# Storing expert results by halves of a tile, and casting one expert's weights on load instead of ahead

**Profiler page.** How to read it: one execution, slowest core, us unless ns; L and a number is a source line. 1 busy time by engine, 2 the same in 40 slices (tenths; PEclk the granted TensorE clock), 3 DMA queues, 4 the chain that set the end, 5 groups by cost and what they waited for, 6 DMA issues and landing times. The chain is left out here.

```text
span 1982.3 us, 30133 instructions; the slowest of 8 cores (1948.0 to 1982.3 us)
## 1 busy us (share of the span) xinstructions
PE 1632.0 (82%) x10079; PEld 825.0 (42%) x10254; DVE 647.4 (33%) x1282; ACT 751.0 (38%) x1564; POOL 564.5 (28%) x590
## 2 busy tenths in 40 slices
PE   1687899999999953679989997779849999987887
PEld 0333444444444422345555553433314444443443
DVE  4273212212221234455554344375311222211221
ACT  2512232223323212277776666511213433433332
POOL 3103211221222223144543334001013434253342
PEclk9997999999999976899999997899879999998999
DMA  9997998999899978479997899995999888689763
GB/s 248 223 133 131 209 201 235 180 213 214 235 194 213 202 199 201 117 122 147 153 142 99 98 103 196 159 120 90 170 254 262 216 223 209 191 153 216 154 122 50
DMA packets 95804, 346.68 MB, mean 175 GB/s; under 512 B 20445, under 2 KB 20701, under 8 KB 91284
## 3 DMA queue, kind: packets, MB, share of 16 engines
q0 software_dynamic: 70080, 215.88, 67.4%
q1 hardware_dynamic: 23364, 119.93, 18.2%
q10 hardware_dynamic: 2192, 8.65, 1.5%
HBM read 415.30 MB, written 146.53 MB: 283 GB/s over the span
## 5 line engine op out<-in xcount | busy, mean ns | idle before, releaser
L579 PE MATMUL bk<-m,m 128*128 128x512 bf16 (+1 forms) x2076 | 443.6, 371 | 36.4 <-issue 12.8
L597 PE MATMUL bk<-m,m 128*128 128x512 bf16 x1778 | 423.4, 387 | 28.2 <-DVE m L1066 24.4
L579 PEld LDWEIGHTS bk<-m,m 128*128 128x128 bf16 x2112 | 198.8, 99 | 270.4 <-issue 58.7
L1156 POOL DMA_INDIRECT m<-zd,m x135 | 142.2, 1053 | 516.1 <-issue 196.6
L597 PEld LDWEIGHTS bk<-m,m 128*128 128x128 bf16 x1840 | 177.7, 99 | 227.2 <-issue 45.7
L733 ACT ACTIVATE m<-bk,m 128x512 bf16<-128x512 f32 (+1 forms) x264 | 172.1, 658 | 248.0 <-PE bk L579 245.4
L1069 DVE TENSOR_SCALAR m<-bk,m 128x512 f32<-128x512 f32 x150 | 108.9, 749 | 441.6 <-PE bk L597 438.7
L805 ACT COPY m<-bk 128x1024 bf16<-128x1024 bf16 x135 | 136.2, 1010 | 136.8 <-PE bk L707 136.8
L353 POOL DMA_DIRECT2D m<-eW x144 | 79.7, 575 | 300.7 <-PE bk L579 163.0
L1799 POOL TENSOR_TENSOR m<-m,m 128x768 bf16<-128x768 bf16 x64 | 104.9, 1640 | 209.0 <-DVE m L1776 209.0
L1527 PE MATMUL bk<-m,m 128*128 128x256 bf16 (+1 forms) x1088 | 136.9, 283 | 29.7 <-ACT m L1663 14.3
(11 more groups left out here) (162 smaller groups left out, 1542.4 us busy)
## 6 DMA issues: line engine op xcount, KB each, us to landing
m<-eW POOLq DMA_DIRECT2D x128, 512.0 KB, 16.1
m<-wb SPq DMA_DIRECT2D x32, 2048.0 KB, 13.3
wb<-eW POOLq DMA_DIRECT2D x72, 512.0 KB, 11.5
Yd<-m SPq DMA_DIRECT2D x60, 512.0 KB
wb<-eW POOLq DMA_DIRECT2D x8, 2048.0 KB, 65.7
m<-x ACTq DMA_DIRECT2D x4, 2048.0 KB, 22.5
zd<-m SPq DMA_DIRECT2D x32, 256.0 KB, 14.5
out<-m SPq DMA_DIRECT2D x16, 512.0 KB, 31.3
```

The source lines that it names most:

```text
L579: mm = pe.matmul(bank[2 + n % 2][:, 0:w], wt[:, c, dh * P:(dh + 1) * P], XT[:, c, 0:w] if subs[i][2] == 4 else XT5[:, c, :], start=(c == 0 ...
L597: mm = pe.matmul(ybank[q % 3], H[:, c, b * P:b * P + P], wt[:, c, 512 * n:512 * n + 512], start=(c == 0), stop=(c == DC - 1))
L1156: g.indirect_dma_start(xrow[h], None, zd, bass.IndirectOffsetOnAxis(ap=idx[:, b0 + b:b0 + b + 1], axis=0), bounds_check=last_row, oob_is_e ...
```

**Old kernel.**

- median of 3 runs: 2004.4 us (1988.26 to 2056.86)
- profiled execution, its time: 1983.95 us
- span of its slowest core (of 1948.0 to 1982.3): 1982.3 us
- TensorE matmul busy: 1632.0 us (82%)
- VectorE / ScalarE / GpSimd busy: 647.4 / 751.0 / 564.5 us
- HBM read / written: 415.30 / 146.53 MB
- packets of the HBM and gather traffic: 95804, 346.68 MB

**Computes.**

```python
def ffn(x):                       # mixture of 15 experts and a shared one
    shared = relu(xt @ sW1 + sb1) @ sW2 + sb2
    probs = softmax(xt @ router_W + router_b)
    top_p, top_i = top_k(probs, 3)
    cw = zeros((n, 15)).at[arange(n)[:, None], top_i].set(top_p)
    h = relu(einsum('nd,edh->neh', xt, eW1) + eb1)
    ye = einsum('neh,ehd->ned', h, eW2) + eb2
    return shared + einsum('ned,ne->nd', ye, cw)

x = x + 0.5 * ffn(layernorm(x))   # layer 1, 1024 x 1024 weights, fp32
x = x + attn(layernorm(x))        # layer 2, 16 heads, window of 64
x = x + 0.5 * ffn(layernorm(x))   # layer 3, the same weights as layer 1
```

**Change tried.** Two things. In layer 1 each 128x512 half of a result tile has a store and a semaphore of its own, and VectorE waits, before it evicts a half, for the store of that half of the buffer only. In layer 3 expert 8 moves from `CONV_M` to `DIRECT`: its two conversions behind the first gathers fall away, SyncE no longer loads it from `wb`, and GpSimd loads it with a cast in the rounds of experts 5 (first matrix) and 6 (second).

```diff
-CONV_1, CONV_A, CONV_3, DIRECT = (12,), (0, 1, 2, 3, 5, 6, 7, 9, 13), (10,), (11, 14)
-CONV_M = (4, 8)
+CONV_1, CONV_A, CONV_3, DIRECT = (12,), (0, 1, 2, 3, 5, 6, 7, 9, 13), (10,), (8, 11, 14)
+CONV_M = (4,)
...
-        yst = [sig(f"y_stored{i}") for i in range(2)]
+        yst = [[sig(f"y_stored{i}_{n}") for n in range(2)] for i in range(2)]
...
-                        if yb >= nys:
-                            done = yst if load_x else ost
-                            v.wait_ge(*done[yb % nys].at((ps, yb - nys)))
+                        if not load_x and yb >= nys:
+                            v.wait_ge(*ost[yb % nys].at((ps, yb - nys)))
                         for n in range(2):
+                            if load_x and yb >= nys:
+                                v.wait_ge(*yst[yb % nys][n].at((ps, yb - nys)))
                             q = yseq[it + (n,)]
...
-                        sy.wait_ge(*yev.at((ps, yseq[("m2", i, b, 1)])))
-                        sy.dma_start(Yd[P * (b0 + b):P * (b0 + b + 1), :],
-                                     yt[yb % nys]).then_inc(*yst[yb % nys].up((ps, yb), 16))
+                        for n in range(2):
+                            sy.wait_ge(*yev.at((ps, yseq[("m2", i, b, n)])))
+                            sy.dma_start(Yd[P * (b0 + b):P * (b0 + b + 1), 512 * n:512 * n + 512],
+                                         yt[yb % nys][:, 512 * n:512 * n + 512]
+                                         ).then_inc(*yst[yb % nys][n].up((ps, yb), 16))
                 for yb in (len(ybn) - 2, len(ybn) - 1):
-                    sy.wait_ge(*yst[yb % nys].at((ps, yb)))
+                    for n in range(2):
+                        sy.wait_ge(*yst[yb % nys][n].at((ps, yb)))
```

**Outcome.** The kernel now needs 1.0% less time.

| | before | after |
|---|---|---|
| median, 4 runs each | 2001.56 us | 1973.32 us |
| ratio (95% interval) | | 0.9899 (0.9869 to 0.9928) |
| span of the slowest core in the profiled execution | 1982.3 us | 1971.9 us |

The change is 1.0% faster, some 20 us (0.0101 x 2001.56). The medians stand 28 us apart because each set holds disturbed runs, which the ratio leaves out. The profile before is of core 2 and the profile after of core 1, each the slowest of its execution.

A forecast was written before the change was run, and what follows sets the result against it. It took TensorE to set the pace in layer 1, and in layer 3 to wait for gathers queued behind conversions. Gains of 14 + 30 less 12 gave 32 us off 2004.4, so 1972 us, range 1944 to 2002.

The forecast's parts named there:

- The first wait of layer 3: Layer 3, second expert's gathers: with half the queued conversions gone they come some 30 us sooner, gaining about 30 us.
- The cast load of expert 8: Layer 3, rounds 5 and 6: loading expert 8 with a cast in eight pieces between gathers and scatters costs 12 us.
- The halved stores: Layer 1: first halves leave one eviction earlier, gaining 12 to 16 us of TensorE's 24.4 us wait for evictions.
- The rival that would have made the kernel slower: Layer 3: cast loads hold up several rounds for 45 us, giving about 2029 us; slower by over 2% had chance 0.08.

**Why the prediction was right in layer 3 and wrong in layer 1.**

The main cause of the measured gain is that expert 8's two conversions no longer stand in GpSimd's DMA queue ahead of the gathers of layer 3's second expert. With only this part of the change the kernel took 0.9884 of the time before, with both parts 0.9899, and with only the halved stores 1.0008. From the last shared-expert matmul to the first eviction of layer 3 the mean core needed 54.3 us before and 28.6 us after. TensorE's wait for the second expert's rows, 18.8 to 27.3 us on the eight cores, is gone on all of them. Before, it ended on each core 1.5 to 2.3 us after the last of the four conversions had landed.

That the forecast of 1972 us stands beside a median of 1973.32 us is in part luck. The gain by the ratio is 20 us and not 32, and the 2004.4 us that it was taken from were some 11 us above what the ratio gives for the kernel before (1973.32 / 0.9899 = 1993.5 us). The two errors cancel.

- **The first wait of layer 3 (priced at 30 us: held).** The step was that four conversions stand ahead of the gathers in GpSimd's queue, that with two of them gone the gathers come some 30 us sooner, and that this removes 26.8 us of wait and 6 us of slow clock. Leaving expert 8's conversion out with nothing in its place gave a ratio of 0.9835 (0.9756 to 0.9913), some 33 us of the 1982 us there. In the profiled executions 25.7 us of it are in the way to the first eviction and 7.2 us in the rounds of layer 3. The queue emptied more than 30 us sooner: the last conversion landed 103.8 us after its issue before and 51.1 us after, so that the gathers no longer met it at all. In the stretch of the wait the granted clock is 0.60 before and 1.00 after on one core, 1440 to 1470 us: before, TensorE had been idle for 23.9 us there. The Trainium skill, in "TensorE: Matmul & The Clock Gate", "Part 1: The HAM clock gate", tells of a clock that follows how busy TensorE has been; the trace agrees in that the idle time and the low clock lie in the same stretch.

- **The cast load of expert 8 (priced at 12 us: held, measured 9 to 10).** The step took one more expert that is loaded between gathers to cost what the later ones do in waits and clock. Beside the kernel with no conversion and no load of this expert's own weights, the one with the cast load needs 8.8 us more in the rounds of layer 3, and the ratios differ by 0.0049 or 10 us. It comes in the same form as behind expert 11, which was loaded with a cast before as well: TensorE is busy 18.72 of 30 us at a clock of 0.77 in the stretch behind the load, against 28.12 at 1.00 without it.

- **The halved stores (priced at 12 to 16 us gained: wrong, measured none).** The step that failed: the first half leaves one eviction earlier, and this was to take away half to two thirds of the 24.4 us that TensorE waited for VectorE. The bytes stay the same, so the 120 smaller stores were priced at nothing. With the halves alone the ratio is 1.0008 (0.9979 to 1.0037), and VectorE's wait for the stores rises from 113.1 to 199.4 us in the mean over the cores. While stores were queued, a half of 128 rows of 2 KB took 3.7 us, and a whole tile of 128 rows of 4 KB took 4.1 us. So the first half leaves an eviction earlier, but the two halves need 7.4 us where the whole needed 4.1 us, and the tile is done later. When each tile was instead stored in two pieces of 64 rows of 4 KB, as many stores and of the same size, 128 rows took 4.5 us and VectorE's wait was 121.1 us: it is the number of rows that counts, much more than that of stores or of bytes.

- **Why so much waiting of VectorE did little harm.** Much of the extra wait lies behind the last blocks of an expert, where TensorE runs the next expert's first matmul group for 14 us and needs none of the PSUM banks that wait to be evicted. In one round (core 3, at 420 us), the last eviction of the expert ended at 443.91 us, 9.35 us after that group had begun, where before it was 1.74 us (431.25 against 429.51). TensorE's own wait for evictions went from 22.1 to 15.1 us with the halves alone and to 19.9 us with both parts of the change, means of the cores.

- **Why even the saved waiting did not come back as time.** TensorE's waits became fewer and longer, and a long one lowers the clock: behind a wait of 8.85 us eight matmuls took 3.57 us instead of 1.89. The mean granted clock over layer 1 fell from 0.991 to 0.986 with the halves alone and to 0.983 with both parts, which is at most 2.8 and 4.4 us more lost to the clock (the share not granted times the length of the layer: 4.5, 7.2 and 8.8 us). All of TensorE's waits in layer 1 fell by 6.0 and 1.8 us. Together that is 3.2 us won and 2.6 us lost; the layer was measured 1.7 us shorter and 3.4 us longer.

What makes rows the unit shows in the DMA counts of one core in layer 1, from 300 to 700 us. Before:

```profile
DMA packets 22761, 86.57 MB, mean 216 GB/s; under 512 B 3224, under 2 KB 3224, under 8 KB 22224
q0 software_dynamic: 15826, 54.76, 79.8%
q1 hardware_dynamic: 6910, 31.45, 20.5%
```

After:

```profile
DMA packets 28258, 84.44 MB, mean 211 GB/s; under 512 B 3831, under 2 KB 3831, under 8 KB 27720
q0 software_dynamic: 15484, 53.52, 78.7%
q1 hardware_dynamic: 12748, 30.56, 23.2%
```

Here q0 is GpSimd's queue and q1 SyncE's. The two together take all of the 16 engines' time, before as after. A packet of GpSimd's queue takes 323 ns (79.8% of 16 x 400 us over 15826), one of SyncE's 190 ns before and 116 ns after. As an estimate: if each engine serves the two queues in turn, a packet at a time, a store of 128 rows is 8 turns on each of 16 engines (its 4-byte packets left out), 8 x (323 + 190) = 4.1 us whole and 8 x (323 + 116) = 3.5 us half, close to the measured 4.1 and 3.7. While stores were queued without a break, SyncE's queue passed 35 packets a us before, 39 with both parts of the change and 35 with the row halves, and GpSimd's 40, 41 and 40: nearly one for one each time. The order on a single engine is not shown. The Trainium skill states in "DMA: Bandwidth & Descriptors", under "Queues, rings and completion order", that each engine goes round between the queues that have work, one packet at a time; the counts agree. The same place calls about 9 to 17 descriptors a typical packet. By that a half store of 8 rows an engine would be one turn, however many bytes it has, and so would a store of 4 rows. The runs differ from it: two stores of 64 rows took 4.5 us, not twice the 4.1 us of one store of 128, and the one-for-one count stayed, so that here each row acts as a packet of its own.

The sum of the terms as measured is 33 - 9 + 0 = 24 us, near the 20 us of the ratio (interval 14 to 26 us); the forecast had 30 - 12 + 14 = 32. The rival that would have made the kernel slower had cast loads that hold up several rounds for 45 us; it was real in kind but cost a fifth of that.

**What to carry to other kernels.**

When a queue shares saturated DMA engines with another, count the rows of its stores before their bytes. Cutting each row in two doubled the rows, and the tile was done later; cutting by rows kept their number, and still each store more had its price (in its one execution layer 1 took 9.5 us longer). Neither cut paid here. Bulk transfers that are needed late belong behind the gathers that are needed at once, or in pieces between them (the first was not run here; the second cost less than the wait it removed), and each piece has a price of its own, so ask of every one which wait it moves and not only which it removes. And before a wait of an off-path engine is taken for a gain, look at what the pacing engine does meanwhile: on the slowest core 125 us of VectorE's waiting were 24 us of TensorE's, and with the halves alone layer 1 was no more than 1.7 us shorter in the mean. Fewer and longer waits of TensorE are not worth the same as many short ones, as the clock falls in the long ones.

**What the runs showed of the hardware.**

Not expected: the time of a store beside a busy casting queue went by its rows. 128 rows took 3.7 us with 2 KB each and 4.1 us with 4 KB each, and about 284 packets of SyncE's queue passed in 7 us with either. Also not expected: splitting a tile's store into two stores of 64 rows, the rows as long as before, made it 4.5 us instead of 4.1 us. The second store adds 16 packets of 4 bytes to 144, and this alone would give the 4.5 us. In the one execution layer 1 took 9.5 us longer (530.3 against 520.8 us): 5.1 us in TensorE's waits, and up to 4.9 us in a granted clock of 0.982 instead of 0.991.
